# Attention on one core: the next image's normalised channels pass through PSUM, come first on VectorE, and images end with values tiles

## The chip, the cores and the metric

The kernel runs on one core of a Trainium2 chip. TensorE multiplies, VectorE and ScalarE take its results out of PSUM, GpSimd adds in SBUF, and SyncE issues all transfers. The metric is the device time of one execution in microseconds (us); less is better.

## What is computed

Two attention blocks stand one behind the other on 8 images of 512 channels by 1024 positions, all in float32. In both, an image is normalised in 32 groups of channels, projected to queries, keys and values, goes through softmax attention with 8 heads of 64 channels, and is projected again. The first block normalises each token after that and adds the image; the second adds it at once. Cut to what matters:

```
# block 0
x = _group_norm(hidden_states, gn_gamma, gn_beta).reshape(B, C, H * W).transpose(0, 2, 1)
q, k, v = x @ wq.T + bq, x @ wk.T + bk, x @ wv.T + bv          # then 8 heads of 64
probs = softmax(einsum('bhid,bhjd->bhij', q * scale, k))
ctx = einsum('bhij,bhjd->bhid', probs, v)
out = _layer_norm(ctx @ wo.T + bo, ln_gamma, ln_beta)
return out + residual
# block 1: the same with its own weights, and no layer norm
return hout + xf
```

## The kernel before

**Layers, images, units.** A layer is one block. Within a layer the engines loop over images (seven in a hardware loop, the eighth written out behind it), and an image has eight units `u`: unit `u` is one pair of heads (`u // 2`) and one half of the 1024 queries (`u % 2`). Each engine has its own program; semaphores, which count up over images (`Count`), are all that ties them.

**One unit on TensorE.** Eight steps `jt`, one for each tile of 128 keys, in which `score_pair` makes the scores of two heads in a pair of banks of `scores_ps` (eight products) and `max_pair` makes products of the *following* unit in a pair of banks of `max_ps` (two products), from which VectorE takes the largest of each row (`row_max`, L743, two banks or 1024 columns at a time). So every step needs VectorE to have read the banks of two steps ago. ScalarE takes the exponentials, GpSimd adds them up. Then follow `sums` of the unit before, `values` (32 products), `turn_maxima` (L373), and the projections listed for this unit in `TILES`: two or three tiles of 12 products, each 128x512, L325, for queries or keys of later units. ScalarE takes a tile's high part out of PSUM, VectorE its low part (`split_q` L732, `split_k` L726); high and low parts together carry float32 through products of the faster 32-bit type.

**The next image in the shadow of this one.** While an image runs, the next one's four channel tiles (`x_in`, two buffers of 128x1024) are read for statistics in units 0 and 1, the group statistics come in units 2 to 4, and the tiles are read again and normalised in units 5 and 6 (`X_IN`): ScalarE normalises a tile in place in `x_in` (L567) and copies the high part into `xn` (L574), VectorE subtracts that to get the low part (`split_x`, L720). Unit 6 then projects the next image's first query and key tiles, `("q", 8), ("k", 4, 0), ("k", 4, 1)`, from all four channel tiles. Unit 5 has no projections. Before these splits VectorE does in each unit, in program order: eight `row_max`, `both_halves`, `scale_context` of the unit before (a reciprocal and a product), and `split_w`, the low part of a weight tile that is loaded four units ahead (`w_raw`, one buffer).

**The boundary.** Behind unit 7 TensorE makes eight output tiles `o` (L440), eight values tiles `v` of the next image (L343), and in layer 0 eight turned tiles `t` (`token_turn`, L450), in the order o, v, t. In layer 0 VectorE takes an `o` out of PSUM, takes its statistics, normalises it (`out_token`, `norm_token`); TensorE turns it; ScalarE applies the affine step (`ln_affine`, L606), and VectorE adds the image (`add_residual`, L795). The first scores of the next image go into banks that `ln_affine` reads, so they wait for its last tile. VectorE also takes each `v` out of PSUM (`take_v`, L738). After the last instruction of an image each engine jumps back to its loop's start (VectorE's loop is line L887).

Of the kernel before, what the change touches and what calls it, by code (L numbers as in the profile page):

```python
# [16 lines left out]
CT = C // P  # L17
# [25 lines left out]
TILE_BANKS = (0, 1, 3)  # L43
TURN_BANK = 2
# [4 lines left out]
X_IN = ((), (), (), (), (), (0, 1), (2, 3), ())  # L49

# [20 lines left out]
def attention_blocks(nc, x, out, middle, weights, wv_in, wo_in, columns, rows, constants):  # L71
    with ExitStack() as ctx_:
# [125 lines left out]

        def v_bank(jt):
            return (3, 0, 1)[jt % 3]  # L200
# [6 lines left out]
        def _(sp):  # L207
# [11 lines left out]
            def load_stats(layer, b, source, img, ct):  # L219
                if ct < 2:  # L220
                    sp.wait_ge(x_low.sem, x_low.at(layer, b, CT))
                else:
                    sp.wait_ge(bn_done.sem, bn_done.at(layer, b + 1, ct - 1))
                sp.dma_start(x_in[:, ct % 2, :], source[img, columns_of(ct), :]).then_inc(x_loaded[ct % 2].sem, 16)

            def load_norm(layer, b, source, img, ct):
                if ct < 2:
                    sp.wait_ge(bn_done.sem, bn_done.at(layer, b + 1, ct + 3))
                else:
                    sp.wait_ge(x_low.sem, x_low.at(layer, b + 1, ct - 1))  # L230
# [24 lines left out]
            def image(layer, b, last=False):  # L255
                final = last and layer == LAYERS - 1
                source, nxt = ((middle, 0) if last else ((x, middle)[layer], b + 1))
                for u in range(UNITS):
                    if u + 4 < 2 * PAIRS or not final:
                        if last and not final and 0 < u <= CT:  # L260
                            sp.wait_ge(wv_low, 1 + u)
                        load_w(layer, b, u + 4, last)
# [48 lines left out]
        def _(pe):  # L311
            def group_means(layer, b):
                pe.wait_ge(bn_done.sem, bn_done.at(layer, b, CT))
                pe.matmul(max_ps[:, 3, 0:CT * PARTS], group_mean, part_means, start=True, stop=True)\
                    .then_inc(gn_mean_acc.sem, 1)

            def group_vars(layer, b):
                pe.wait_ge(gn_step.sem, gn_step.at(layer, b, 4))
                pe.matmul(max_ps[:, 3, 0:CT * PARTS], group_mean, g_exp[:, :], start=True, stop=True)\
# [16 lines left out]
            def q_tile(layer, b, u, dst):  # L336
                pe.wait_ge(w_low.sem, w_low.at(layer, b, 2 * (u // 2) + 2))
                project(dst, 0, u // 2, u % 2, range(CT), q_acc)
# [21 lines left out]
            def tiles_read(layer, b, later, u, first):  # L360

                last_of = {kind: what for kind, *what in TILES[u][first:]}
# [13 lines left out]
            def score_pair(layer, b, u, jt):  # L376
# [76 lines left out]
            def next_v(layer, b, jt):  # L453
                if jt == 0:
                    pass
                elif jt == 1:
                    pe.wait_ge(q_low.sem, q_low.at(layer, b, 2))
                elif jt == 2:
                    pe.wait_ge(k_low.sem, k_low.at(layer, b, 3))
                else:  # L460
# [5 lines left out]
            def image(layer, b, last=False):  # L466
                final = last and layer == LAYERS - 1
                later = (layer + 1, 0) if last else (layer, b + 1)
                for u in range(UNITS):
                    follows = (layer, b, u + 1) if u + 1 < UNITS else (*later, 0)  # L470
                    more = u + 1 < UNITS or not final
                    for jt in range(KT):
                        score_pair(layer, b, u, jt)
# [536 lines left out]
```

## Time and profile before

| what | value |
|---|---|
| median of 3 runs | 4101.84 us (4101.08 to 4104.84) |
| the profiled execution, its own time | 4101.24 us |
| its span, first to last instruction | 4099.1 us |
| TensorE busy | 3936.3 us, 96% of the span |
| VectorE busy | 2750.6 us, 67% |
| ScalarE, GpSimd busy | 41%, 55% |
| mean granted TensorE clock | 0.989 of full speed |

The profiled execution's time is its span and 2.1 us around it. A busy TensorE is not TensorE at its peak, but the 163 us of the span in which it is idle, and the stretches in which its clock is granted at half speed, are time that the other engines or the order of the work cost. The share of VectorE is an average over units that have very different loads.

### The profile page before, as it was taken

How to read it: one execution, taken by the hardware profiler on the slowest of the kernel's cores; microseconds unless marked ns; L12 is line 12 of the kernel's file. 1: busy time of each engine (PE TensorE's matmuls, PEld its weight loads, DVE VectorE, ACT ScalarE, POOL GpSimd, SP SyncE). 2: the span in 40 equal slices, each digit the busy share in tenths (PEclk: the TensorE clock that was granted, in tenths of full speed). 3: DMA queues.
4: the chain of work that ended last, by engine and by line, in shares of the span. 5: the costliest groups of instructions: out<-in, count | busy, mean ns of one | idle time of the engine just before them, and what ended most of it. 6: DMA issues, size and time to landing. Idle time of an engine off the chain costs nothing.

```text
span 4099.1 us, 58960 instructions
## 1 busy us (share of the span) xinstructions
PE 3936.3 (96%) x21312; PEld 2421.9 (59%) x21312; DVE 2750.6 (67%) x2971; ACT 1678.8 (41%) x2050; POOL 2267.8 (55%) x1034
## 2 busy tenths in 40 slices
PE   7999999999999999999999999999999999999999
PEld 5656556565565556656566565665655656565564
DVE  6766757767677676776767657476675757757464
ACT  3434524445344453444534435243452524525242
POOL 2745636556375572754737546374563736637275
PEclk9999999999999999999999999999999999999999
DMA  2012020120100201102111110101101011020101
GB/s 87 22 37 63 27 63 22 32 68 27 56 28 26 73 27 50 34 21 70 44 60 34 36 63 26 62 21 47 52 26 62 21 54 47 24 75 21 47 14 36
DMA packets 124315, 174.83 MB, mean 43 GB/s; under 512 B 8448, under 2 KB 74112, under 8 KB 123648
## 3 DMA queue, kind: packets, MB, share of 16 engines
q1 hardware_dynamic: 124032, 170.88, 13.1%
q8 instruction: 199, 3.26, 0.3%
q14 instruction: 84, 0.69, 0.1%
HBM read 137.29 MB, written 33.55 MB: 42 GB/s over the span
## 4 chain that ended last, share of the span: by engine, by line
PE 83%; DVE 11%; issue 3%; ACT 1%; DMA 0%; POOL 0%; DVEq 0%; POOLq 0%; SPq 0%; ACTq 0%
PE max_ps L325 18%; PE scores_ps L413 16%; PE scores_ps L399 16%; PE scores_ps L440 11%; PE max_ps L343 7%; PE max_ps L356 5%; PE scores_ps L402 5%; DVE half_max L743 4%; DVE xn L720 3%; DVE scores_ps L755 2%; PE scores_ps L424 2%; PE max_ps L373 1%; PE scores_ps L450 1%; PE scores_ps L343 1%; DVE wqk L668 0%
## 5 line engine op out<-in xcount | busy, mean ns | idle before, releaser
L927 POOL TENSOR_TENSOR e_sum<-e_sum,e 128x1024 f32<-128x1024 f32 x768 | 1880.2, 2448 | 66.4
L594 ACT ACTIVATE e<-scores_ps 128x1024 f32<-128x1024 f32 x1024 | 1050.3, 1026 | 669.7 <-PE scores_ps L402 605.8
L743 DVE TENSOR_REDUCE half_max<-max_ps 128x2 f32<-128x1024 f32 x1024 | 1204.6, 1221 | 78.3 <-PE max_ps L356 65.5
L924 POOL TENSOR_TENSOR e_sum<-e 128x1024 f32<-128x1024 f32 x128 | 311.2, 2431 | 1319.4 <-ACT e L594 1319.4
L413 PE MATMUL scores_ps<-e,v 128*64 128x512 f32 x4096 | 901.5, 592 | 0.0
L325 PE MATMUL max_ps<-xn,wqk 128*128 128x512 f32 x3048 | 751.8, 405 | 59.9 <-DVE xn L720 53.8
L325 PEld LDWEIGHTS max_ps<-xn,wqk 128*128 128x128 f32 x3048 | 584.3, 195 | 186.8 <-issue 59.0
L413 PEld LDWEIGHTS scores_ps<-e,v 128*64 128x64 f32 x4096 | 293.1, 137 | 581.0 <-issue 565.5
L399 PE MATMUL scores_ps<-q_high_t,k_high_t 64*128 64x512 f32 x2048 | 456.6, 432 | 40.2 <-issue 20.6
L356 PE MATMUL max_ps<-k_high_t,q_high_t 64*128 64x512 f32 x2048 | 422.9, 397 | 39.8 <-DVE half_max L743 26.3
L755 DVE RECIPROCAL scores_ps<-scores_ps 128x512 f32<-128x512 f32 x128 | 429.5, 3355 | 21.7 <-PE scores_ps L424 21.7
L399 PE MATMUL scores_ps<-q_low_t,k_high_t 64*128 64x512 f32 x2048 | 417.2, 393 | 0.2 <-issue 0.2
L399 PE MATMUL scores_ps<-q_high_t,k_low_t 64*128 64x512 f32 x2048 | 416.8, 393 | 0.0
L402 PE MATMUL scores_ps<-shift,one_rows 64*128 64x512 f32 x2048 | 416.7, 392 | 0.0
L343 PE MATMUL max_ps<-wv,xn 128*128 128x512 f32 x1440 | 389.9, 420 | 0.0
L732 DVE SCALAR_TENSOR_TENSOR q_low_t<-max_ps,bqs,q_high_t 128x512 fp32r<-128x512 f32 x127 | 95.3, 750 | 432.9 <-ACT q_high_t L583 432.9
L599 ACT ACTIVATE heads_out<-scores_ps 128x512 f32<-128x512 f32 x128 | 76.4, 597 | 662.3 <-PE scores_ps L413 662.3
L343 PEld LDWEIGHTS max_ps<-wv,xn 128*128 128x128 f32 x1440 | 270.2, 188 | 99.8 <-issue 50.2
L399 PEld LDWEIGHTS scores_ps<-q_high_t,k_high_t 64*128 64x128 f32 x2048 | 198.3, 185 | 210.8 <-issue 110.7
L726 DVE SCALAR_TENSOR_TENSOR k_low_t<-max_ps,cols,k_high_t 128x512 fp32r<-128x512 f32 x127 | 95.3, 750 | 256.6 <-ACT k_high_t L578 256.6
L356 PEld LDWEIGHTS max_ps<-k_high_t,q_high_t 64*128 64x128 f32 x2048 | 204.8, 185 | 101.8 <-DVE half_max L743 34.1
L933 POOL TENSOR_TENSOR small<-small 128x1 f32<-128x1 f32 x64 | 48.3, 755 | 390.8 <-DVE small L781 390.8
(80 smaller groups left out, 3294.0 us busy)
## 6 DMA issues: line engine op xcount, KB each, us to landing
w_raw<-in_wqk SPq DMA_DIRECT2D x128, 256.0 KB, 2.7
x_in<-middle SPq DMA_DIRECT2D x64, 512.0 KB, 4.2
x_in<-in_x SPq DMA_DIRECT2D x56, 512.0 KB, 4.3
x_res<-in_x SPq DMA_DIRECT2D x64, 256.0 KB, 3.0
middle<-y_out SPq DMA_DIRECT2D x64, 256.0 KB, 2.5
x_res<-middle SPq DMA_DIRECT2D x64, 256.0 KB, 3.2
out<-y_out SPq DMA_DIRECT2D x64, 256.0 KB, 2.1
heads_out<-in_x SPq DMA_DIRECT2D x4, 512.0 KB, 5.1
```

The lines of the kernel that those rows point to most:

```text
L325: mm = pe.matmul(dst, wqk[:, pair % 2, which, w_part, columns_of(kt)], xn[:, x_part, kt, columns_of(half, HALF)], start=kt == 0 and n == 0 ...
L343: mm = pe.matmul(dst, xn[:, x_part, kt, columns_of(jt)], wv[:, w_part, kt, :], start=kt == 0 and n == 0, stop=kt == CT - 1 and n == 2)
L356: mm = pe.matmul(max_ps[:, bank + head, :], q_high_t[OWN[head], q_slot(u), columns_of(it)], k_high_t[OWN[head], u // 2 % 2, columns_of(hal ...
L399: pe.matmul(scores_ps[:, bank + head, :], k_part[OWN[head], ring, keys], q_part[OWN[head], slot, :], start=n == 0, stop=False)
L402: mm = pe.matmul(scores_ps[:, bank + head, :], one_rows[OWN[head], :], shift[OWN[head], u % 2, :], start=False, stop=True)
L413: mm = pe.matmul(scores_ps[OWN[head], VALUE_BANK, :], v[:, jt, at:at + D], e[:, jt, head, :], start=jt == 0, stop=jt == KT - 1)
L440: mm = pe.matmul(scores_ps[:, 2 + n % 2, :], lhs, rhs, start=kt == 0, stop=kt == CT - 1)
L594: nc.scalar.activation(e[:, jt, :, :], scores_ps[:, score_banks(jt):score_banks(jt) + 2, :], ACT.Exp)\
L743: nc.vector.tensor_reduce(half_max[:, it, :, half], max_ps[:, bank:bank + 2, :], AX_X, ALU.max, negate=True)\
L755: nc.vector.reciprocal(total, total).then_inc(inv_done.sem, 1)
L924: nc.gpsimd.tensor_tensor(total, e[:, 0, :, :], e[:, 1, :, :], ALU.add).then_inc(sum_done.sem, 1)
L927: nc.gpsimd.tensor_tensor(total, total, e[:, jt, :, :], ALU.add).then_inc(sum_done.sem, 1)
```

## The change

- `normalise` writes its result to PSUM (`x_bank`) and no longer back to `x_in`: even channel tiles to banks 2 and 3 of `scores_ps`, odd ones to banks 0 and 1 of `max_ps`. ScalarE's copy and VectorE's `split_x` read it there. The second scores of units 6 and 7 wait for the low parts that lay in their banks; an odd tile waits until the row maxima are taken.
- VectorE does the splits of unit 6 ahead of `scale_context`, those of unit 5 behind it; ScalarE does them ahead of its weight tile.
- Weight tile 9 moves from unit 5 to the end of unit 4 (`W_IN`).
- The first projection of a unit goes to bank 3 of `max_ps`, the others to 0 and 1. So the first maxima of a unit wait for that first tile's low part, and the second maxima for the others'; before, the first waited for a third tile alone and the second for all. The group statistics move from bank 3 to bank 1.
- The first query tile of the next image waits for each channel tile as it comes to it (`parts`), not for all four.
- `BOUNDARY` gives the order of the boundary, on TensorE and VectorE. In layer 1, where there are no `t`, it is the same list without them.
- Loads into `x_in` wait for the normalised tile, not for its low part.

```diff
-TILE_BANKS = (0, 1, 3)
-TURN_BANK = 2
+TILE_BANKS = (3, 0, 1)
+TURN_BANK, STAT_BANK = 2, 1
...
+W_IN = (((4,), ()), ((5,), ()), ((6,), ()), ((7,), ()), ((8,), (9,)), ((), ()), ((10,), ()), ((11,), ()))
+BOUNDARY = (("o", 0), ("o", 1), ("v", 0), ("o", 2), ("t", 0), ("o", 3), ("t", 1), ("v", 1),
+            ("o", 4), ("t", 2), ("o", 5), ("t", 3), ("v", 2), ("o", 6), ("t", 4), ("o", 7), ("t", 5), ("v", 3),
+            ("t", 6), ("v", 4), ("t", 7), ("v", 5), ("v", 6), ("v", 7))
...
+        def x_bank(ct):
+            return (max_ps[:, 0:2, :] if ct % 2 else scores_ps[:, 2:4, :]).rearrange("p c t -> p (c t)")
...
-            def project(dst, which, pair, half, chunks, ready):
+            def project(dst, which, pair, half, chunks, ready, parts=None):
                 for kt in chunks:
+                    if parts:
+                        pe.wait_ge(x_low.sem, x_low.at(*parts, kt + 1))
...
+                    if jt == 1 and later:
+                        pe.wait_ge(x_low.sem, x_low.at(*later, X_IN[u - 1][-1] + 1))
...
-                                tiles_read(layer, b, later, u - 1, (2, 0)[jt])
+                                tiles_read(layer, b, later, u - 1, (slice(0, 1), slice(1, None))[jt])
...
-                        if ahead:
-                            pe.wait_ge(x_low.sem, x_low.at(*owner, CT))
...
-            def normalise(layer, b, ct, tile):
+            def normalise(layer, b, ct, tile, dst):
                 act.wait_ge(gn_coef.sem, gn_coef.at(layer, b, 4))
-                nc.scalar.activation(tile, tile, ACT.Identity, bias=g_shift[:, ct:ct + 1], scale=g_scale[:, ct:ct + 1])\
+                nc.scalar.activation(dst, tile, ACT.Identity, bias=g_shift[:, ct:ct + 1], scale=g_scale[:, ct:ct + 1])\
...
+                    for ct in X_IN[u] if not final else ():
+                        if ct % 2:
+                            act.wait_ge(max_done.sem, max_done.at(layer, b, KT * (u + 2)))
+                        else:
+                            act.wait_ge(exp_done.sem, exp_done.at(layer, b, KT * (u + 1)))
+                        normalise(*later, ct, x_tile(layer, b, ct), x_bank(ct))
+                        split_x(*later, ct, x_bank(ct))
...
+                    if u == UNITS - 2:
+                        for ct in xs:
+                            split_x(*later, ct, x_bank(ct))
                     if u:
                         scale_context(layer, b, u - 1)
-                    if u + 4 < 2 * PAIRS or not final:
-                        split_w(layer, b, u + 4, last)
+                    if u < UNITS - 2:
+                        for ct in xs:
+                            split_x(*later, ct, x_bank(ct))
```

On VectorE, the rows behind the eighth row maximum of unit 6 (`neg_max` is `both_halves`, `wqk` a weight tile, `xn` the channel splits, `q_low_t` the first projected tile) stood like this before:

```order
L749 TENSOR_REDUCE neg_max<-half_max 128x4x2
L755 RECIPROCAL scores_ps<-scores_ps 128x512
L759 TENSOR_TENSOR heads_out<-heads_out,scores_ps 128x512
L666 REGISTER_ALU
L668 SCALAR_TENSOR_TENSOR wqk<-w_raw,wqk 128x512
L719 REGISTER_ALU
L720 TENSOR_TENSOR xn<-x_in,xn 128x1024
L719 REGISTER_ALU
L720 TENSOR_TENSOR xn<-x_in,xn 128x1024
L731 ISA
L732 SCALAR_TENSOR_TENSOR q_low_t<-max_ps,bqs,q_high_t 128x512
```

and stand like this in the changed kernel:

```order
L766 TENSOR_REDUCE neg_max<-half_max 128x4x2
L736 REGISTER_ALU
L737 TENSOR_TENSOR xn<-scores_ps,xn 128x1024
L736 REGISTER_ALU
L737 TENSOR_TENSOR xn<-max_ps,xn 128x1024
L772 RECIPROCAL scores_ps<-scores_ps 128x512
L776 TENSOR_TENSOR heads_out<-heads_out,scores_ps 128x512
L683 REGISTER_ALU
L685 SCALAR_TENSOR_TENSOR wqk<-w_raw,wqk 128x512
L748 ISA
L749 SCALAR_TENSOR_TENSOR q_low_t<-max_ps,bqs,q_high_t 128x512
```

The two splits moved ahead of the reciprocal, the product and the weight tile, and one of their two inputs now lies in PSUM.

On TensorE, the end of an image of layer 0 (`wo` is an `o`, `wv` a `v`, `y_tok` a `t`, and the branch is the jump back to the next image's scores) before:

```order
L440 MATMUL scores_ps<-wo,heads_out 128x512 x4
L461 REGISTER_ALU
L343 MATMUL max_ps<-wv,xn 128x512 x12
L450 MATMUL scores_ps<-consts,y_tok 128x128 x4
L461 REGISTER_ALU
L343 MATMUL max_ps<-wv,xn 128x512 x12
L450 MATMUL scores_ps<-consts,y_tok 128x128 x4
L542 REGISTER_ALU
L542 COMPARE_AND_BRANCH
```

and in the changed kernel:

```order
L465 MATMUL scores_ps<-consts,y_tok 128x128 x4
L356 MATMUL max_ps<-wv,xn 128x512 x12
L465 MATMUL scores_ps<-consts,y_tok 128x128 x4
L356 MATMUL max_ps<-wv,xn 128x512 x12
L474 REGISTER_ALU
L356 MATMUL max_ps<-wv,xn 128x512 x12
L474 REGISTER_ALU
L356 MATMUL max_ps<-wv,xn 128x512 x12
L552 REGISTER_ALU
L552 COMPARE_AND_BRANCH
```

The last turned tile now has three values tiles behind it, and the values tiles that stood between earlier `o` are fewer.

On VectorE, the last rows of the same image (`y_out` with `x_res` is `add_residual`, `v` is `take_v`) before:

```order
L787 TENSOR_SCALAR y_tok<-y_tok,small 128x512
L737 REGISTER_ALU
L738 TENSOR_TENSOR v<-max_ps,bias_rows 128x512
L795 TENSOR_TENSOR y_out<-y_out,x_res 128x512 x2
L887 REGISTER_ALU
L887 COMPARE_AND_BRANCH
```

and in the changed kernel:

```order
L812 TENSOR_TENSOR y_out<-y_out,x_res 128x512
L754 REGISTER_ALU
L755 TENSOR_TENSOR v<-max_ps,bias_rows 128x512
L754 REGISTER_ALU
L755 TENSOR_TENSOR v<-max_ps,bias_rows 128x512
L754 REGISTER_ALU
L755 TENSOR_TENSOR v<-max_ps,bias_rows 128x512
L915 REGISTER_ALU
L915 COMPARE_AND_BRANCH
```

VectorE's jump now stands behind the last values tile, not behind the last addition of the image.

## Rows read from the trace of the kernel before

**Rows 1.** The page: the span.

```profile
span 4099.1 us, 58960 instructions
```

**Rows 2.** Waits of TensorE: who <- whom: us in total, times, longest.

```profile
PE max_ps L325 <- DVE xn L720: 53.8, 17, 3.9
PE max_ps L356 <- DVE half_max L743: 26.3, 18, 2.0
PE scores_ps L399 <- issue: 20.8, 8, 3.7
...
PE max_ps L356 <- DVE q_low_t L732: 6.9, 16, 0.4
PE max_ps L356 <- DVE k_low_t L726: 6.5, 15, 0.4
...
PE scores_ps L399 <- ACT y_out L606: 3.4, 2, 1.7
```

**Rows 3.** TensorE's timeline, layer 1: start, us, instruction, count, [idle before <-releaser].

```profile
2252.75 8.44 PE L325 MATMUL max_ps<-xn,wqk 128*128 128x512 f32 x36
...
2280.90 0.51 PE L399 MATMUL scores_ps<-q_high_t,k_high_t 64*128 64x512 f32 x2 [0.84 <-ACT shift L588]
...
2304.51 10.06 PE L325 MATMUL max_ps<-xn,wqk 128*128 128x512 f32 x36 [3.54 <-DVE xn L720]
```

**Rows 4.** VectorE's timeline, units 5 and 6 of that image.

```profile
2278.15 6.72 DVE L720 TENSOR_TENSOR xn<-x_in,xn 128x1024 fp32r<-128x1024 f32 x2
...
2294.04 3.36 DVE L755 RECIPROCAL scores_ps<-scores_ps 128x512 f32<-128x512 f32 x1
...
2299.88 4.50 DVE L720 TENSOR_TENSOR xn<-x_in,xn 128x1024 fp32r<-128x1024 f32 x2
```

**Rows 5.** ScalarE's timeline, unit 6 of that image.

```profile
2293.85 1.23 ACT L567 ACTIVATE x_in<-x_in,small 128x1024 f32<-128x1024 f32 x1
2295.11 1.06 ACT L574 ACTIVATE xn<-x_in 128x1024 fp32r<-128x1024 f32 x1
```

**Rows 6.** Three tiles on VectorE: count, duration ns min/median/max, first and last start.

```profile
L720 DVE TENSOR_TENSOR xn<-x_in,xn x60: 1209/3367/3429, 207.6 to 3799.2; 128x1024 fp32r<-128x1024 f32 x60
...
L726 DVE SCALAR_TENSOR_TENSOR k_low_t<-max_ps,cols,k_high_t x127: 733/751/752, 28.5 to 4004.2; 128x512 fp32r<-128x512 f32 x127
...
L668 DVE SCALAR_TENSOR_TENSOR wqk<-w_raw,wqk x128: 683/1109/2793, 5.7 to 3971.4; 128x512 fp32r<-128x512 f32 x128
```

**Rows 7.** Windows: stretch, us, busy by engine, PEclk, DMA share, GB/s.

```profile
589.10:594.80 5.70, 5.70 (x28) 4.84 (x30) 1.43 (x2) 2.05 (x2) 0.29 (x1) 0.50 0.82 262
848.90:854.50 5.60, 4.75 (x38) 3.66 (x38) 2.47 (x3) 3.86 (x4) 2.00 (x1) 1.00 0.85 251
...
2304.50:2314.50 10.00, 9.99 (x36) 7.81 (x36) 1.50 (x2) 1.38 (x2) 0.00 (x0) 0.83 0.01 4
```

**Rows 8.** TensorE's timeline at the end of a layer-0 and a layer-1 image.

```profile
848.93 0.50 PE L399 MATMUL scores_ps<-q_high_t,k_high_t 64*128 64x512 f32 x2 [3.25 <-issue]
...
854.53 0.51 PE L356 MATMUL max_ps<-k_high_t,q_high_t 64*128 64x512 f32 x2 [0.85 <-DVE half_max L743]
...
2383.46 6.02 PE L343 MATMUL max_ps<-wv,xn 128*128 128x512 f32 x24
2389.62 0.49 PE L399 MATMUL scores_ps<-q_high_t,k_high_t 64*128 64x512 f32 x2
```

**Rows 9.** Line L887 on VectorE's sequencer, 847 to 851 us: as rows 6.

```profile
L887 DVEq COMPARE_BRANCH  x1: 63/63/63, 847.5 to 847.5; - x1
L887 DVEq FUSED_REGOPS  x1: 63/63/63, 850.4 to 850.4; - x1
```

**Rows 10.** VectorE's timeline behind that jump.

```profile
850.51 1.22 DVE L743 TENSOR_REDUCE half_max<-max_ps 128x2 f32<-128x1024 f32 x1 [2.45 <-PE max_ps L356]
853.25 4.62 DVE L743 TENSOR_REDUCE half_max<-max_ps 128x2 f32<-128x1024 f32 x4 [1.51 <-PE max_ps L356]
```

**Rows 11.** GpSimd's timeline between units 4 and 5 of the layer-1 image.

```profile
2265.39 2.41 POOL L924 TENSOR_TENSOR e_sum<-e 128x1024 f32<-128x1024 f32 x1 [9.71 <-ACT e L594]
```

More of the change, by code:

```diff
@@ L258, in image @@
                 for u in range(UNITS):
-                    if u + 4 < 2 * PAIRS or not final:
-                        if last and not final and 0 < u <= CT:
-                            sp.wait_ge(wv_low, 1 + u)
-                        load_w(layer, b, u + 4, last)
+                    for i in W_IN[u][0] + W_IN[u][1]:
+                        if i < 2 * PAIRS or not final:
+                            if last and not final and 0 < u <= CT:
+                                sp.wait_ge(wv_low, 1 + u)
+                            load_w(layer, b, i, last)
                     if final:
@@ L334, in k_tile, with q_tile @@
                 project(dst, 1, pair, half, chunks, k_acc)
[L336 removed]
+            def q_tile(layer, b, u, dst, parts=None):
                 pe.wait_ge(w_low.sem, w_low.at(layer, b, 2 * (u // 2) + 2))
[L338 removed]
+                project(dst, 0, u // 2, u % 2, range(CT), q_acc, parts)
             def v_tile(layer, b, jt, dst):
@@ L358, in max_pair, with tiles_read @@
                 mm.then_inc(max_acc.sem, 1)
-            def tiles_read(layer, b, later, u, first):
-                last_of = {kind: what for kind, *what in TILES[u][first:]}
+            def tiles_read(layer, b, later, u, some):
+                last_of = {kind: what for kind, *what in TILES[u][some]}
                 for kind, what in last_of.items():
@@ L472, in image @@
                     for jt in range(KT):
-                        score_pair(layer, b, u, jt)
+                        score_pair(layer, b, u, jt, later if u and X_IN[u - 1] and not final else None)
                         if more:
@@ L505, in image @@
                 sums(layer, b, UNITS - 1)
-                for n in range(OUT_TILES + 1):
-                    if n < OUT_TILES:
-                        if n == 0:
-                            pe.wait_ge(wo_loaded, 16 * (layer + 1))
+                pe.wait_ge(wo_loaded, 16 * (layer + 1))
+                for what, n in BOUNDARY:
+                    if what == "o":
                         out_tile(layer, b, n)
-                    if n and not final:
-                        next_v(*later, n - 1)
-                    if n and layer == 0:
-                        token_turn(b, n - 1)
+                    elif what == "v" and not final:
+                        next_v(*later, n)
+                    elif what == "t" and layer == 0:
+                        token_turn(b, n)
             pe.wait_ge(setup_in, 16)
@@ L616, in image @@
                         exponentials(layer, b, u, jt)
-                    if u + 4 < 2 * PAIRS or not final:
-                        split_w(layer, b, u + 4, last)
+                    for ct in X_IN[u] if not final else ():
[5 more added lines that the diff above has]
+                        split_x(*later, ct, x_bank(ct))
+                    for i in W_IN[u][0]:
+                        if i < 2 * PAIRS or not final:
+                            split_w(layer, b, i, last)
                     if last and not final and u < CT:
                         split_wv(u)
-                    for ct in X_IN[u] if not final else ():
-                        tile = x_tile(layer, b, ct)
-                        normalise(*later, ct, tile)
-                        split_x(*later, ct, tile)
                     take_context(layer, b, u)
@@ L637, in image @@
                             split_k(*owner, what[0] % PAIRS, what[1], src)
+                    for i in W_IN[u][1]:
+                        if i < 2 * PAIRS or not final:
+                            split_w(layer, b, i, last)
                 for n in range(OUT_TILES if layer == 0 else 0):
```

61 lines of the change are left out of this document (32 added, 29 removed).

## Prediction

> **What bounds the kernel now.** I read the page first: the span is 4099.1 us [rows 1], and TensorE is busy in 96% of it, so a change that moves none of its products can only win back its waits and what its clock loses. Next I read TensorE's waits [rows 2]. The reader is to see six causes that this change touches: 53.8 us on the low parts of the next image's channels; 26.3 us on row maxima; 20.8 us put down to issue; 3.4 us on ScalarE's affine step; 6.9 and 6.5 us on the low part of the last projected tile. They are 118 us. Then I looked at where these waits lie, in the timelines of single images, and at the clock there.
>
> *Unit 6.* VectorE's splits of unit 5 take 6.72 us, to 2284.87 [rows 4]. Unit 6's scores begin at 2280.90 [rows 3], and its first row maximum could be taken some 1.5 us later (848.93 to 850.51 in another unit, [rows 8, 10]), so VectorE comes late: that is most of the 26.3 us (15 times 1.6, the longest 2.0). The splits of unit 6 end at 2304.38 [rows 4], and the next image's first query tile, ready to begin at 2301.0, begins at 2304.51 [rows 3]: 3.54 us, 15 times in a run. Behind this wait the granted clock is 0.83 over the three tiles [rows 7], so a part of them runs at 1.2 GHz, not 2.4: the 36 products take 10.06 us, where the same 36 of unit 4, without a wait ahead, take 8.44 [rows 3]. That is 1.6 us more for each image.
>
> *Image ends of layer 0.* The first scores of the next image wait 3.25 us [rows 8]; six ends have 3.2 to 3.7 us, and the last two, which have no jump back to the loop's start, 1.7 each (the 3.4 us of [rows 2]). At some ends the clock then falls: 0.50 for 5.7 us behind the end at 589, 1.00 behind that at 849 [rows 7]. Three ends look like the first, a fourth has 3.1 us of it. Layer 1, whose images end with two values tiles, shows no such wait: they end at 2389.48, and the scores begin at 2389.62 [rows 8].
>
> **The change, part by part.**
>
> *a. The wait on the channels, 53.4 us (15 times; the other two waits of the 53.8 are small).* In unit 6 ScalarE now starts with the channels. In the clock of the trace before, the first normalisation comes about 0.6 us earlier than 2293.85 [rows 5], when a weight tile stood ahead of it. Two normalisations and two copies (1.23 and 1.06 us each, [rows 5]) then end by 2297.9, and VectorE, which has nothing ahead of the splits but the maxima, ends the second split some 1.3 us behind, at 2299.2. The query tile can begin at 2301.0 and, since it now waits channel by channel, needs the last one only after nine of twelve products, 2.1 us later. So 3.9 us are to spare and the wait goes. Writing to PSUM by ScalarE is not in the trace. The nearest row is the same operation into SBUF, 1.23 us; a cost twice that would still leave 1.4 us. The reciprocal (3.36 us, [rows 4]) and what follows it move behind the splits and end by 2304.6, while the low part of the first projected tile can't begin before 2304.4, so at most some 0.2 us is late, and the maxima that need this tile come six us later.
>
> *b. The clock behind that wait, 24.3 us (15 times 1.62).* It falls only behind a wait of 3.5 us. With no wait there, I take unit 4's 8.44 us.
>
> *c. Row maxima, 26.3 us.* The splits of unit 5 now begin without a weight tile ahead, at about 2277.0 (2278.15 less its 1.1, the median of [rows 6]), and take one input from PSUM. What such a split costs isn't in the trace. From below it is 1.21 us, the quickest split from SBUF [rows 6]. From above it is 1.50, twice the 512-column split of a key tile, which reads PSUM and takes 0.73 to 0.75 us in all its 127 cases, while splits from SBUF reach 3.43 [rows 6]. I take 1.3, near the key tile's rate. Then VectorE is free at 2279.6. The unit's first maximum can't be taken before 2282.4 (1.5 us behind the first scores), and its second scores, which now wait for these low parts, come at 2282.1: a step of ten products, which run two at a time, takes five times 8.44 / 36 [rows 3], 1.2 us. The wait goes, with 2.5 us to spare.
>
> *d. The last projected tile, 6.5 and 6.9 us.* The first maxima no longer wait for the third tile, and the second come 1.2 us later, behind the 0.43 us that were missing. Both waits go. In their place, in unit 5, weight tile 9 stands ahead of the first row maximum. GpSimd is idle there for 9.71 us [rows 11], so I take the quickest weight tile, 0.68 us [rows 6]. It delays the maximum by 0.6, and TensorE, which runs two steps ahead, by about 0.15: 2.4 us in 16 images. If it cost the median, 1.11, it would be 9 us. The net gain is 11.0.
>
> *e. Image ends of layer 0, 23.8 us of waits (20.4 and 3.4) and 10.1 us of clock* (half of 5.7 us three times, half of 3.1 once). The last turned tile now has three values tiles behind it, 8.2 us (12 products each, by the two that take 6.02 us with overlap, [rows 8]); the affine step needs about 2. So these waits go. Within the boundary each turned tile gets more room than before, apart from the last ones, where VectorE's chain of some 2.9 us has a values tile and a turned tile, 3.2 us, to hide in. No wait of size there.
>
> *f. What is late next: VectorE's jump, minus 14.6 us.* VectorE jumps back at 847.5 and goes on at 850.4 [rows 9]: 2.9 us. It takes its first maximum at 850.51, and the second only at 853.25, with 1.51 us idle [rows 10], although the products for it were ready at about 851.5. Before, this lay mostly in the wait of the scores (848.93); what stuck out was the 0.85 us at 854.53 [rows 8]. Now the jump stands behind the last values tile, so it begins as the next scores begin, 1.4 us later relative to them. The first maximum then ends 4.4 us after the last values tile, where the third pair of products wants it at 3.5, by steps of 1.2 (0.9 us), and the second ends at 7.1, where the fourth pair, shifted, wants it at 5.6 (1.5 us). That is 2.4 us at each of the six ends with a jump in layer 0. In layer 1 VectorE already ended with a values tile, and [rows 8] show no wait.
>
> The sum is 53.4 + 24.3 + 26.3 + 11.0 + 23.8 + 10.1 - 14.6 = 134.3. The span becomes 3964.8, and with the 2.1 us around it **3967 us**. The profiled execution, 4101.24, lies 0.6 us below the median of the runs, so I give 3967 for the median too. The other moved things (the bank of the group statistics, the order of banks) meet no wait in rows 2 and count nothing; the loads of unit 5 and 6 may start earlier and were not waited for.
>
> **The rivals.**
>
> 1. *VectorE's jump stays hidden*: the sum without f, 3952. Nothing in the rows says that the jump can begin before the last values tile is there; only that the second pause, 1.5 us, may lie elsewhere in the new code.
> 2. *TensorE's jump is exposed too.* TensorE has its own jump at an image's end; at the six ends with one the wait was 3.2 to 3.7 us, without one 1.7. If values tiles in front don't hide it, the scores start about 3.3 us late at each of six ends, with VectorE's maxima another 0.9 late behind them and some 1.7 us of clock: 5.9 in place of 2.4, or 21 us more, 3988. Against it: layer 1 has jumps too, and 0.14 us there. The Trainium skill, "Runtime: NRT & Kernel Launch", Instruction fetch mechanics, says that a taken branch out of the fetched window stalls until the target has been fetched; for VectorE [rows 9] agree, for TensorE the row at 2389.62 shows that work queued ahead can cover it.
> 3. *The split from PSUM is no quicker* than the 3.4 us median from SBUF [rows 6]. Unit 5's splits end at 2283.8, 1.4 to 1.7 late, nearly as before, so c's 24 us stay: 3991. Unit 6 would still be in time (2300.9 against 2303.1). The 127 key tiles speak against it.
> 4. *Slower: the new wait of the first maxima for the first tile's low part.* It comes at six unit starts in each image, 96 in all. It makes the kernel slower than before if each costs over 1.4 us (134 / 96). The first of two tiles ends 2.8 us before the unit does and the maxima come 1 us after; its high and low part take 1.5. So VectorE would have to come 2.3 + 1.4 = 3.7 us late. Even the third tile's low part, two tiles later, was only 0.43 us late [rows 2].
>
> **How the numbers follow.** The forecast has a chance of 0.70; its own range, from the bounds of c, d and f (9 us of weight tiles, half of f) and small waits not seen, is 3957 to 3980. Rival 1 has 0.12, rival 2 0.08, rival 3 0.05, rival 4 0.02; 0.03 is left for a mix that ends near 4000 or nowhere. The range goes from rival 1 to rival 2: 3948 to 3988. A measurement of this kernel can tell about 0.2%, 8 us, from no change. All cases but rival 4 and a part of the rest lie beyond that: faster 0.97, within it 0.01, slower 0.02.
>
> **What would show it.** Right: no wait of the L325 products on `xn`; a granted clock of 1.00 over unit 6's three tiles and their 36 products in 8.4 us; splits of 1.2 to 1.5 us; scores that follow the last values tile of layer 0 at once, and then two waits on row maxima of about 0.9 and 1.5 us at six places, with 2.9 us between VectorE's branch and its next instruction. Wrong: a split of over 2 us, a clock of 0.50 behind image ends, a wait at a unit's first maxima, or an image of layer 1 that isn't about 7.5 us shorter.

## The result, and the profile after

The changed kernel takes 3939.24 us (median; 3937.02 to 3941.4) where the kernel before took 4101.46 in the same runs: a ratio of 0.9604, 95% interval 0.9588 to 0.9621. That is 28 us below the forecast and 9 us below its range. The profiled execution took 3937.51 us. From the page after, its span and TensorE's busy time (against [rows 1]):

```profile
span 3935.4 us, 58931 instructions
...
PE 3878.0 (99%) x21312; PEld 2404.2 (61%) x21312; DVE 2629.4 (67%) x2971; ACT 1679.9 (43%) x2050; POOL 2242.0 (57%) x1034
```

The span is 163.7 us shorter, where the sum said 134.3. The same products now keep TensorE busy for 58.3 us less, and it is idle for 57.4 us in place of 162.8. TensorE's waits after, as in [rows 2]:

```profile
PE scores_ps L414 <- ACT shift L598: 15.4, 18, 1.0
...
PE max_ps L369 <- DVE half_max L760: 7.3, 9, 1.2
...
PE scores_ps L414 <- issue: 4.8, 6, 1.2
...
PE max_ps L338 <- DVE xn L737: 0.7, 3, 0.3
```

The 53.8 us on the channels are 0.7, the 26.3 on row maxima 7.3, the 20.8 of issue 4.8. Of the waits on the last projected tile one of 0.2 us is left. The same image of layer 1 as in [rows 3, 4], on TensorE and then on VectorE:

```profile
2178.75 0.50 PE L414 MATMUL scores_ps<-q_high_t,k_high_t 64*128 64x512 f32 x2 [0.84 <-ACT shift L598]
...
2196.41 0.65 PE L386 MATMUL max_ps<-consts,neg_max 128*65 128x128 f32 x4
...
2196.82 8.44 PE L338 MATMUL max_ps<-xn,wqk 128*128 128x512 f32 x36
```

```profile
2180.22 9.66 DVE L760 TENSOR_REDUCE half_max<-max_ps 128x2 f32<-128x1024 f32 x8 [2.95 <-PE max_ps L369]
...
2191.98 1.23 DVE L737 TENSOR_TENSOR xn<-scores_ps,xn 128x1024 fp32r<-128x1024 f32 x1 [1.90 <-ACT xn L584]
2194.22 1.22 DVE L737 TENSOR_TENSOR xn<-max_ps,xn 128x1024 fp32r<-128x1024 f32 x1 [1.01 <-ACT xn L584]
```

VectorE now waits 2.95 us for the unit's first maximum, where it came late before. The second split ends at 2195.44, 1.4 us before the query tile begins, and the tile needs it only after nine products. From unit 6's first scores to that tile it is 18.07 us, where it was 23.61 [rows 3]: 5.54 less in this one stage.

The windows of [rows 7] after, the starts of two image ends of layer 0 and the three tiles of unit 6, have a granted clock of 1.00, which is 2.4 GHz. But 1.3 us behind the second of these windows the clock falls to 0.50, 1.2 GHz, for 3.4 us (the third row):

```profile
559.20:564.90 5.70, 5.01 (x38) 3.58 (x38) 2.30 (x3) 3.50 (x4) 2.14 (x1) 1.00 0.07 25
805.90:811.50 5.60, 5.02 (x38) 3.61 (x38) 1.72 (x3) 3.24 (x4) 1.99 (x1) 1.00 0.05 17
812.80:816.20 3.40, 3.40 (x19) 2.69 (x16) 2.89 (x3) 1.02 (x1) 3.32 (x2) 0.50 0.00 0
2196.80:2205.30 8.50, 8.50 (x41) 6.79 (x41) 4.71 (x5) 2.28 (x5) 2.59 (x2) 1.00 0.32 95
```

So one of the six image ends with a jump still has the half clock, where four had it before. The scores of unit 0 take 13.12 us behind it, and 10.88 to 11.67 behind the other five.

The image end that answers to [rows 8, 9], on TensorE and on VectorE's sequencer:

```profile
805.95 0.50 PE L414 MATMUL scores_ps<-q_high_t,k_high_t 64*128 64x512 f32 x2 [0.61 <-issue]
...
809.87 0.50 PE L369 MATMUL max_ps<-k_high_t,q_high_t 64*128 64x512 f32 x2 [0.34 <-DVE half_max L760]
...
812.45 0.54 PE L369 MATMUL max_ps<-k_high_t,q_high_t 64*128 64x512 f32 x2 [1.15 <-DVE half_max L760]
```

```profile
L915 DVEq COMPARE_BRANCH  x1: 63/63/63, 805.5 to 805.5; - x1
L915 DVEq FUSED_REGOPS  x1: 63/63/63, 808.5 to 808.5; - x1
```

VectorE's jump takes 3.0 us here and is exposed, as step f said, in two waits on row maxima at the third and fourth pair; 0.61 us of issue are TensorE's own. Behind these waits, at 812.8, the clock fell; behind the sixth end, with waits of 0.66, 0.38 and 1.16 us, it stayed at 1.00.

Where the time came from shows best when the stages are timed from the start of one kind of product to the start of the next, which takes no idle time and no modelled end into the reckoning. Summed over all images, by TensorE's timelines before and after (2.3 of step c's 26.3 us, three waits of 0.59, 0.85 and 0.87, lay at image ends, and stand with e and f here):

| step | stage | forecast, us | start to start, us |
|---|---|---|---|
| a | unit 6, turned maxima to first tile | 53.4 | 57.1 |
| b | unit 6, three tiles | 24.3 | 25.9 |
| c | unit 6, scores | 24.0 | 26.5 |
| d | units 5 and 7, scores | 11.0 | 19.0 |
| e, f, rest of c | boundary, and unit 0's scores behind it | 21.6 | 32.6 |
| | unit 0's scores in the first image | 0 | 1.5 |
| | elsewhere | 0 | 1.1 |
| | sum | 134.3 | 163.7 |

The first image's 1.5 us are no gain of the change: no boundary stands ahead of it, the clock is 0.50 there for 3.4 us in the trace before and 1.00 in the trace after, and variants of the changed kernel have it either way (0.50 in `a_late`, 1.00 in `a_sbuf`).

### The profile page after: what moved, and what is told of

It reads as the page before. It is cut to its first block, busy times and chain, and to the rows that moved or that the text cites. A ratio compares the mean times of both kernels' runs of the same rounds, so it can differ in the third digit from the quotient of the medians.

```text
span 3935.4 us, 58931 instructions
## 1 busy us (share of the span) xinstructions
PE 3878.0 (99%) x21312; PEld 2404.2 (61%) x21312; DVE 2629.4 (67%) x2971; ACT 1679.9 (43%) x2050; POOL 2242.0 (57%) x1034
## 4 chain that ended last, share of the span: by engine, by line
PE 96%; DVE 1%; issue 1%; ACT 1%; POOL 0%; DMA 0%; POOLq 0%; SPq 0%; DVEq 0%; ACTq 0%
PE scores_ps L428 22%; PE scores_ps L414 19%; PE max_ps L338 18%; PE scores_ps L455 11%; PE max_ps L356 8%; PE max_ps L369 6%; PE scores_ps L417 6%; PE scores_ps L439 3%; PE max_ps L386 2%; PE scores_ps L465 1%; PE scores_ps L356 1%; DVE half_max L760 0%; POOL e_sum L955 0%; ACT shift L598 0%; ACT heads_out L609 0%
## 5 line engine op out<-in xcount | busy, mean ns | idle before, releaser
L955 POOL TENSOR_TENSOR e_sum<-e_sum,e 128x1024 f32<-128x1024 f32 x768 | 1858.0, 2419 | 66.5
L338 PE MATMUL max_ps<-xn,wqk 128*128 128x512 f32 x3048 | 725.0, 394 | 6.8 <-issue 6.1
L338 PEld LDWEIGHTS max_ps<-xn,wqk 128*128 128x128 f32 x3048 | 564.5, 188 | 123.4 <-issue 6.2
L356 PE MATMUL max_ps<-wv,xn 128*128 128x512 f32 x1440 | 358.1, 402 | 0.0
L369 PEld LDWEIGHTS max_ps<-k_high_t,q_high_t 64*128 64x128 f32 x2048 | 206.4, 184 | 53.4 <-DVE half_max L760 14.9
L455 PE MATMUL scores_ps<-wo,heads_out 128*128 128x512 f32 x512 | 229.7, 594 | 0.0
```

The source lines that it names most:

```text
L338: mm = pe.matmul(dst, wqk[:, pair % 2, which, w_part, columns_of(kt)], xn[:, x_part, kt, columns_of(half, HALF)], start=kt == 0 and n == 0 ...
L356: mm = pe.matmul(dst, xn[:, x_part, kt, columns_of(jt)], wv[:, w_part, kt, :], start=kt == 0 and n == 0, stop=kt == CT - 1 and n == 2)
L369: mm = pe.matmul(max_ps[:, bank + head, :], q_high_t[OWN[head], q_slot(u), columns_of(it)], k_high_t[OWN[head], u // 2 % 2, columns_of(hal ...
L455: mm = pe.matmul(scores_ps[:, 2 + n % 2, :], lhs, rhs, start=kt == 0, stop=kt == CT - 1)
L955: nc.gpsimd.tensor_tensor(total, total, e[:, jt, :, :], ALU.add).then_inc(sum_done.sem, 1)
```

## Experiments

All ratios are to the kernel before, run on the same chip. No experiment leaves out a part of the computation.

**The halves of the change.** `b_banks` is the kernel before with the order of banks alone, `b_ends` the kernel before with `BOUNDARY` alone (on TensorE and VectorE), `a_old_ends` the changed kernel with the old boundary.

```diff
# b_banks, on the kernel before
-TILE_BANKS = (0, 1, 3)
+TILE_BANKS = (3, 0, 1)
...
-                                tiles_read(layer, b, later, u - 1, (2, 0)[jt])
+                                tiles_read(layer, b, later, u - 1, (slice(0, 1), slice(1, None))[jt])
# b_ends, on the kernel before
-                for n in range(OUT_TILES + 1):
+                for what, n in BOUNDARY:
```

> The kernel before with one part of the change alone: the banks of the projected tiles and of the group statistics, and the waits of the first and second maxima that go with them. By the theory of the prediction (a wait costs what the idle column says) it wins the 6.9 and 6.5 us of waits on the last projected tile's low part, 13.4 us: 4088 us. By the rival (the idle column counts from the modelled end of a product that overlaps its successor, so that each wait costs some 0.2 us more than its idle time) it wins 0.6 us in each of 31 places, 18.9 us: 4082 us, and the score stretches of units 5 and 7 in its trace are 0.6 us shorter than before, not 0.43.

> The kernel before with the new order of the boundary alone, on TensorE and VectorE. By the prediction's step e and f (waits 23.8, clock 10.1, maxima at three ends 2.3, less 14.6 for VectorE's jump) it wins 21.6 us: 4080 us. By the rival (each turned tile of layer 0 waited some 0.15 to 0.2 us for its normalised token, in the shadow of a modelled product, and the waits at the ends cost more than their idle time) it wins 30 to 32 us: 4070 us, and the eight output, eight values and eight turned tiles of a layer-0 image take 53.4 us in place of 54.8.

> The changed kernel with the old order of the boundary. Mirror of the run before: by the prediction's steps 21.6 us slower than the changed kernel, 3961 us; by the rival 30 to 32 us slower, 3970 us. If the clock fell at the ends only because of something in units 5 to 7, it stays at full speed here and some 10 us of that are missing: 3951 to 3960 us.

Measured: `b_banks` 4087.09 us, 0.9969 (0.9956 to 0.9981); `b_ends` 4066.99, 0.9918 (0.9905 to 0.9932); `a_old_ends` 3972.2, 0.9689 (0.9675 to 0.9702), 33 us above the changed kernel. With the banks alone the 31 scores stages of units 5 and 7 are each 0.62 us shorter, 19 us, as the rival in the expectation had it; the clock behind unit 6's wait takes 6.5 us back. That the whole comes out at 13.8, near the 13.4 of the other theory, is luck. With the boundary alone, each looped boundary of layer 0 goes from 58.20 to 54.14 us, in the median. The boundary is worth 33 to 34 us on either kernel, not the some 20 that my steps give it. TensorE's waits in `b_banks` and then in `b_ends` show that neither half touches unit 6's two waits:

```profile
PE max_ps L325 <- DVE xn L718: 54.1, 17, 3.9
PE max_ps L356 <- DVE half_max L741: 23.2, 18, 2.0
PE scores_ps L399 <- issue: 20.9, 9, 3.6
```

```profile
PE max_ps L328 <- DVE xn L722: 54.0, 17, 3.9
PE max_ps L359 <- DVE half_max L745: 29.5, 23, 2.0
...
PE scores_ps L402 <- issue: 4.6, 7, 1.2
```

**The jumps.** `a_straight` is the changed kernel with the seven images of layer 0 written out on TensorE and VectorE, so that neither jumps there.

```diff
-                with pe.Fori(0, B - 1) as b:
-                    image(layer, b)
+                if layer == 0:
+                    for b in range(B - 1):
+                        image(layer, b)
+                else:
+                    with pe.Fori(0, B - 1) as b:
+                        image(layer, b)
# and the same for dve
```

> The changed kernel with layer 0 written out image by image on TensorE and VectorE: no jump at its image ends. If the jumps cost what the trace of the changed kernel shows at the six ends (4.8 us of scores put down to issue and some 7 us of row maxima behind them), it wins 11.8 us by the idle column, 3927 us, or some 14.6 us by the starts, 3925 us. If the pauses behind the jumps come from fetching any code for the first time, straight code has them too and nothing is won: 3939 us.

Measured: 3923.35 us, 0.957 (0.9557 to 0.9584), 15.9 below the changed kernel. Both waits of the image ends, on `half_max` and on issue, are gone from TensorE's list. Start to start, unit 0's scores are 1.86 us shorter in the mean behind each of the six ends (VectorE's jump) and the boundary 0.87 (TensorE's): 16.4 us, of which the half clock at the third end is some 1.9. The size of f stands, but a third of it is TensorE's jump, which I had counted at nothing.

**Turned tiles.** In `a_turn_late` the boundary is o, v, t as before, but each turned tile comes one cycle later, so that its token should be there.

```diff
-BOUNDARY = (("o", 0), ("o", 1), ("v", 0), ("o", 2), ("t", 0), ("o", 3), ("t", 1), ("v", 1),
+BOUNDARY = (("o", 0), ("o", 1), ("v", 0), ("o", 2), ("v", 1), ("t", 0), ("o", 3), ("v", 2), ("t", 1),
...
+            ("v", 6), ("t", 5), ("v", 7), ("t", 6), ("t", 7))
```

> The changed kernel with a boundary in which every turned tile has the same neighbours as in the kernel before (output, values, turned) but comes one cycle later, so that its token has long been normalised. If a turned tile cost more before because it waited for its token, a cycle of three takes some 6.65 us (output 3.43, values 2.74, turned 0.45 to 0.5), and not the 6.83 of the kernel before. If it cost more because of its neighbours (a values tile right behind an output tile), the cycle stays at 6.83. The images end with a turned tile again, so the waits at the ends come back and the time as a whole is 3960 to 3972 us.

Measured: 3984.23 us, 0.9715 (0.9701 to 0.9728), 12 us above the expected range. As a kernel it is worse than the changed one: two turned tiles stand last again, 23.9 us of issue waits are back, and so is the half clock, behind every image end of layer 0. What it was made for is the cycle. TensorE's timeline of one cycle before, and then in this kernel:

```profile
547.90 3.60 PE L440 MATMUL scores_ps<-wo,heads_out 128*128 128x512 f32 x8
550.93 3.31 PE L343 MATMUL max_ps<-wv,xn 128*128 128x512 f32 x12
554.24 0.66 PE L450 MATMUL scores_ps<-consts,y_tok 128*128 128x128 f32 x4
554.73 3.60 PE L440 MATMUL scores_ps<-wo,heads_out 128*128 128x512 f32 x8
```

```profile
550.58 3.60 PE L453 MATMUL scores_ps<-wo,heads_out 128*128 128x512 f32 x8
553.61 3.31 PE L354 MATMUL max_ps<-wv,xn 128*128 128x512 f32 x12
556.76 0.60 PE L463 MATMUL scores_ps<-consts,y_tok 128*128 128x128 f32 x4
557.20 3.60 PE L453 MATMUL scores_ps<-wo,heads_out 128*128 128x512 f32 x8
```

The cycle is 6.62 us in place of 6.83, by 0.15 ahead of the turned tile and 0.06 in it, though neither row has an idle time and the products and their neighbours are the same. Before, the turned tile waited for its token under the modelled end of the values tile. The weight loads tell of it; their waits on the token before, then in the changed kernel, and then in `a_turn_late`:

```profile
PEld scores_ps L450 <- DVE y_tok L787: 24.4, 56, 0.6
```

```profile
PEld scores_ps L465 <- DVE y_tok L804: 9.7, 32, 0.5
```

```profile
PEld scores_ps L463 <- DVE y_tok L802: 19.0, 16, 1.9
```

56 times is seven in each of eight images. 56 times 0.21 is 11.8 us. The 16 waits of `a_turn_late` are those of the two turned tiles that end each image; its cycles have none.

**Which part removed unit 6's waits?** My steps a and c put it to splits from PSUM and to VectorE's new order. `a_sbuf` normalises the channels in place in SBUF again, `a_late` puts unit 6's splits behind `scale_context` again, `a_sbuf_late` does both. Wherever the channels lie in SBUF, here and below, the loads into `x_in` wait for the low part again (the expectation of `c_none` calls them changed).

```diff
# a_sbuf (each split reads x_in again, too)
-                        normalise(*later, ct, x_tile(layer, b, ct), x_bank(ct))
-                        split_x(*later, ct, x_bank(ct))
+                        tile = x_tile(layer, b, ct)
+                        normalise(*later, ct, tile, tile)
+                        split_x(*later, ct, tile)
# a_late
-                    if u == UNITS - 2:
-                        for ct in xs:
-                            split_x(*later, ct, x_bank(ct))
...
-                    if u < UNITS - 2:
+                    if xs:
```

> The changed kernel with the channels normalised in place in SBUF, as before, and VectorE's splits in the new order. By the prediction's step c and its third rival the splits take up to 3.4 us again wherever GpSimd adds; those of unit 5 end 1.4 to 1.7 us too late, and 15 waits of row maxima of 1.5 to 1.7 us come back at the start of unit 6: 24 to 28 us slower than the changed kernel, 3963 to 3967 us. Unit 6's own wait stays away, since the splits come ahead of the reciprocal (their end at 2300.3 against 2303.1 in the clock of the trace before). If the order on VectorE alone is what helped, nothing is lost: 3939 us.

> The changed kernel with unit 6's splits behind the reciprocal and the product, as before, but out of PSUM. In the clock of the trace before the product ends at 2298.1, so two splits of 1.3 us end at 2300.7, and the query tile begins at 2301.0 and needs the last channel at 2303.1. By the way of PSUM alone the wait is gone: 3939 us. If the order is needed, a wait of up to 3.5 us comes back with its half clock, 15 times: up to 3939 + 80 = 4020 us.

> Both undone: channels in SBUF and unit 6's splits behind the product; weight tile 9, the banks, the boundary and the channel-by-channel wait stay new. The splits then end at 2302.8 to 2304.9 in the clock of the trace before; the third channel is wanted at 2302.4 and the fourth at 2303.1, so some 0.5 to 1.8 us of wait come back in unit 6 and, as without PSUM alone, 1.5 to 1.7 us at its start: 35 to 55 us slower than the changed kernel, with some of the half clock; 3974 to 3994 us. If the wait channel by channel does most in unit 6, it is as slow as without PSUM alone, 3963 to 3967 us.

Measured: 3935.87 us, 0.96 (0.9587 to 0.9613); 3936.82, 0.9601 (0.9588 to 0.9614); 3938.16, 0.9607 (0.9594 to 0.962). None differs from the changed kernel. My theory that the quick splits or the order removed the waits fell here. VectorE in `a_sbuf_late` shows why it still comes in time, if barely: two splits take 4.88 us, more than the 2.4 from PSUM but less than the 6.72 of [rows 4], and 0.42 us are left before unit 6's first maximum.

```profile
3137.84 4.88 DVE L732 TENSOR_TENSOR xn<-x_in,xn 128x1024 fp32r<-128x1024 f32 x2
3143.14 1.22 DVE L755 TENSOR_REDUCE half_max<-max_ps 128x2 f32<-128x1024 f32 x1 [0.42 <-PE max_ps L369]
```

Two parts of the change were still there: no weight tile ahead of the splits, and the query tile's wait channel by channel. So in `c_none` all four parts are taken back (banks and boundary stay new), and four more kernels put one of them in each.

```diff
# c_none, beside the edits of a_sbuf and a_late; split_w stands ahead of the splits on ScalarE and VectorE
-W_IN = (((4,), ()), ((5,), ()), ((6,), ()), ((7,), ()), ((8,), (9,)), ((), ()), ((10,), ()), ((11,), ()))
+W_IN = (((4,), ()), ((5,), ()), ((6,), ()), ((7,), ()), ((8,), ()), ((9,), ()), ((10,), ()), ((11,), ()))
...
+                        if ahead:
+                            pe.wait_ge(x_low.sem, x_low.at(*owner, CT))
```

> The changed kernel with all four things that could have removed unit 6's waits taken back together: channels normalised in place in SBUF, VectorE's old order, the weight tiles ahead of the splits again (and tile 9 in unit 5), and the query tile waiting for all four channel tiles. Banks, loads and image ends stay changed. Slack theory (these four act on one chain, and two of them are enough): the stages of unit 6 come back, 15 times 1.74 + 3.78 + 1.53 us, 106 us above the 3938 of the kernel with the first two taken back: 4044. Rival (the banks or the image ends did it): 3938 to 3945.

> As the kernel with all four taken back, but the query tile waits channel by channel. Slack theory: the splits stay as late as before; unit 6's scores wait 1.7 us as before, and the tile 3.5 less the 2.1 us by which its last four... three products of twelve come later, 1.4 us, no longer long enough for the clock: 15 times 3.1, 47 us above 3938: 3985 (3975 to 4005). Rival 1 (the weight tiles alone matter): 4044. Rival 2 (the wait channel by channel alone is enough): 3940.

> As the kernel with all four taken back, but the weight tiles stand behind the splits on ScalarE and VectorE, and tile 9 in unit 4. Slack theory: VectorE ends unit 5 in time (0.4 us to spare), so the scores do not wait, but unit 6's second split ends about 2.1 us after the tile could begin: 15 times 2.1, 32 us above 3938: 3970 (up to 3994 if the clock falls behind a wait of 2.1 us). Rival 1 (weight tiles alone are enough): 3940. Rival 2 (they do nothing): 4044.

> As the kernel with all four taken back, but the channels go through PSUM. Slack theory: in unit 5 VectorE has 2.9 us to spare with splits of 1.2 us, and a weight tile takes 1.3 of it: no wait of the maxima. In unit 6 the second split ends 0.5 us before the tile can begin, and the weight tile (1.3 to 1.9 us) now stands ahead of it: a wait of 0.8 to 1.4, 15 times, without the clock: 3938 + 17 = 3955 (3948 to 3962). Rival (quick splits are worth nothing, as when they alone were undone): 4046. Rival 2 (they are enough alone): 3940.

> As the kernel with all four taken back, but VectorE does unit 6's splits ahead of the reciprocal. Slack theory: unit 5 is as in the kernel with all taken back, 1.65 us of waits on the maxima for each image; unit 6's second split ends some 0.3 us late behind ScalarE's weight tile: 15 times 1.95, 29 us above 3938: 3967 (3960 to 3975). Rival (order worth nothing): 4046. Rival 2 (enough alone): 3940.

| kernel | parts in | median us | to `c_none` | ratio, interval |
|---|---|---|---|---|
| `c_none` | none of the four | 4046.19 | | 0.9876 (0.9861 to 0.9891) |
| `c_parts` | channel by channel | 3987.24 | -59 | 0.9727 (0.9714 to 0.9741) |
| `c_order` | VectorE's order | 3973.83 | -72 | 0.9695 (0.9682 to 0.9708) |
| `c_weights` | weight tiles | 3976.8 | -69 | 0.9702 (0.9689 to 0.9716) |
| `c_psum` | PSUM | 3946.79 | -99 | 0.9627 (0.9613 to 0.964) |
| `a_sbuf_late` | weight tiles, channel by channel | 3938.16 | -108 | 0.9607 (0.9594 to 0.962) |
| changed kernel | all four | 3939.24 | -107 | 0.9604 (0.9588 to 0.9621) |

Alone the four win 59, 72, 69 and 99 us, 299 together; all four win 107. They are not terms of a sum but four ways to the same two waits and the clock behind them: the mean granted clock is 0.991 in the trace of `c_none`, and 0.998 to 1.000 with any one of the four. TensorE's waits on the channels and on row maxima, in `c_none`, `c_parts`, `c_weights`, `c_order` and `c_psum`, say which wait each one reaches:

```profile
PE max_ps L338 <- DVE xn L734: 52.6, 18, 3.6
PE max_ps L369 <- DVE half_max L757: 28.6, 23, 2.0
```

```profile
PE max_ps L369 <- DVE half_max L755: 29.2, 24, 2.0
PE max_ps L338 <- DVE xn L732: 17.9, 32, 1.4
```

```profile
PE max_ps L338 <- DVE xn L734: 30.8, 17, 2.5
...
PE max_ps L369 <- DVE half_max L757: 8.0, 11, 1.1
```

```profile
PE max_ps L369 <- DVE half_max L757: 29.3, 26, 2.0
...
PE max_ps L338 <- DVE xn L734: 8.4, 17, 0.8
```

```profile
PE max_ps L338 <- DVE xn L739: 7.1, 17, 0.8
...
PE max_ps L369 <- DVE half_max L762: 5.9, 8, 1.0
```

The wait channel by channel and the order act in unit 6 only and leave the maxima's 29 us. The weight tiles and PSUM make VectorE free in time for the maxima too; what is left there, 6 to 8 us, are the image ends. The expectations held within 3 us for `c_none` and `c_parts` and within 9 for the others; `c_psum` came out 1 us below its range.

**A version that beats both?** `a_best` adds to `a_straight` an attack on the largest wait left, 0.84 us 18 times on the shift: the maxima are turned in the middle of the values, and ScalarE takes the shift ahead of the context.

```diff
+                    if early and jt == KT // 2:
+                        turn_maxima(*early)
```

> The kernel with layer 0 written out on TensorE and VectorE, and in units without projections the maxima are turned in the middle of the values and ScalarE takes the shift ahead of the context. The wait on the shift is 0.84 us at 18 places, 15.4 us. If all of it lies in the turn and the shift behind the last values: 3923 - 15 = 3908. If ScalarE's context, which the scores' bank needs too, ends 0.6 us later instead: some 3912 to 3920. Rival: the turn amid the values costs as much as it saves: 3923.

Measured: 3927.66 us, 0.9584 (0.957 to 0.9597), no gain over `a_straight`, where 3 to 15 us were hoped for. The wait changes its name, in TensorE's list:

```profile
PE scores_ps L414 <- ACT heads_out L617: 15.3, 17, 0.9
...
PE scores_ps L414 <- ACT shift L606: 1.1, 1, 1.1
```

The scores need the bank that ScalarE's context reads, and that can't be taken before the values end. `a_straight`, 3923.35 us, stays the quickest kernel.

## Why the prediction was off

The direction and the places were right; the forecast was 28 us too high.

- **a, b, c: right in sum.** 101.7 us forecast in unit 6, 109.5 start to start, and `c_none` gives 107 back. The clock is 1.00 over the tiles, and the split from PSUM takes 1.22 us in all 60 cases, at the lower bound of c. Wrong is rival 3's price: with splits no quicker than the median of [rows 6] "c's 24 us stay". `a_sbuf_late` has splits from SBUF, and they don't stay. The median was of splits behind a weight tile. Without one they start 1.2 us earlier, counted from the unit's `neg_max` on VectorE, and the first of each pair in unit 5 then takes 1.56 to 1.76 us where all 15 took 3.37 or 3.38 before: the pair ends 3.0 us earlier in place of 1.2. So neither c nor a rests on PSUM, and the reasons that both gave are not the cause but one of several sufficient ones.
- **a, c and d: mis-sized by the idle column.** I counted a wait as the idle time that its row shows. Between the turned maxima, 2300.32 in the trace before, and the tile of [rows 3] it is 4.19 us; after, 0.41. The wait cost 3.78, the row said 3.54. The row of the trace before:

```profile
2300.32 0.65 PE L373 MATMUL max_ps<-consts,neg_max 128*65 128x128 f32 x4
```

  Its end is modelled 0.65 us behind its start, though the next product can start after 0.41; the 0.24 between are wait, and shown as busy. For a this is 3.7 us, for c (15 waits of 1.6 that cost 1.77) 2.5, and for d, with 31 short waits of 0.43 that cost 0.61, 5.6. The Trainium skill, "Perfetto Trace Analysis", Tensor Engine Instruction (MATMUL, LD_WEIGHTS), says that the end of a product in a profile is estimated, not observed; these rows agree.
- **d: weight tile 9.** It cost nothing, not 2.4: but for one of 0.2 us, the waits on maxima that are left lie at image ends.
- **e: the step that failed most.** "Within the boundary each turned tile gets more room than before ... No wait of size there" counted that room at nothing. The turned tiles had waited before, where the list of TensorE's products showed 0.2 us and that of its weight loads 24.4. By the cycle of `a_turn_late` this is up to 11.8 us; e and f together were short by 11.0. That the two are so close is partly chance: in the changed kernel some weight loads still wait for a token (9.7 us), and f came out larger than forecast. The overlap that hid a part of a and d is likely in the waits of e as well, but no run measured it there. The 10.1 us of clock were counted as all gone; 3.4 us of half clock were left at one end.
- **f: right in size by luck, in part misplaced.** Forecast 14.6, all of it VectorE's; the waits after are 7.3 and 4.8, and without jumps 15.9 us go. VectorE's lateness showed as one wait of 1.0 to 1.1 us at two ends and as two, of 0.1 to 0.4 and 0.9 to 1.2, at the other four, not as 0.9 and 1.5 at each: 11.2 us start to start, with the half clock at one end. What VectorE's jump cost less, TensorE's made up: it showed 0.5 to 1.2 at each end, a piece of rival 2, at a fifth of its price.
- **Rivals 1 and 4** did not come: the jump is exposed, and the first maxima don't wait. Of the signs of being wrong two did: a clock of 0.50 behind an image end, once in six, and an image of layer 1 that is 8.8 us shorter, not 7.5 (start to start, the mean of six).

## What to carry to other kernels

Size a wait by the distance between starts, with and without it, and not by the idle column alone; and read the waits of the weight loads beside those of the products, where short waits lie under a modelled end. When several edits shorten one chain, find how much the chain needs and take the cheapest edits that reach it: here two of four, and neither PSUM nor a new order, did all of it. Before you price a rival, ask which of the other edits would cover for it.

## What the runs showed of the hardware

- A split with one input in PSUM takes 1.21 to 1.23 us in 60 of 60 cases; with both in SBUF 1.56 to 3.41 in `a_sbuf_late`, and there GpSimd's additions beside it are longer too. The splits in the changed kernel and then in `a_sbuf_late`, as in [rows 6]:

```profile
L737 DVE TENSOR_TENSOR xn<-scores_ps,xn x30: 1215/1221/1226, 203.1 to 3636.2; 128x1024 fp32r<-128x1024 f32 x30
L737 DVE TENSOR_TENSOR xn<-max_ps,xn x30: 1212/1219/1225, 204.2 to 3638.5; 128x1024 fp32r<-128x1024 f32 x30
```

```profile
L732 DVE TENSOR_TENSOR xn<-x_in,xn x60: 1561/2800/3414, 203.7 to 3640.1; 128x1024 fp32r<-128x1024 f32 x60
```

  Four additions from the same place of the program, in `a_sbuf_late` and then in the changed kernel:

```profile
3133.51 11.48 POOL L947 TENSOR_TENSOR e_sum<-e_sum,e 128x1024 f32<-128x1024 f32 x4
```

```profile
3133.42 9.72 POOL L955 TENSOR_TENSOR e_sum<-e_sum,e 128x1024 f32<-128x1024 f32 x4
```

  The Trainium skill, "SBUF — State Buffer", Who interferes with whom, says that an instruction of VectorE with two inputs in SBUF contends with GpSimd's reads, and one with at most one, outside certain fast modes, does not. Both traces agree.
- From the start of VectorE's jump back to the start of what follows it takes 2.8 to 3.1 us in layer 0 and 0.3 in layer 1. Layer 1's images have fewer instructions on VectorE (268 in the trace between jumps, where layer 0's have 379); whether that is the reason, no run tested. The rows of layer 1's jump:

```profile
L915 DVEq COMPARE_BRANCH  x1: 67/67/67, 2520.4 to 2520.4; - x1
L915 DVEq FUSED_REGOPS  x1: 63/63/63, 2520.7 to 2520.7; - x1
```

  Writing the loop out moves the instructions without a jump; `a_straight` has no pause there, though its program is longer.
